# Partition sums of one token's rows in three MLPs: one-column fp32 matmuls instead of two wide passes and a diagonal read-out

### Which function is being tuned?

```python
s0 = relu(x @ swi[0]) @ swo[0]
s1 = relu(x @ swi[1]) @ swo[1]
h = relu(einsum('bsd,bdf->bsf', x, wi[type_label]))      # 512 -> 2048
eo = einsum('bsf,bfd->bsd', h, wo[type_label])           # 2048 -> 512
gate_in = concatenate([eo[:, 0], s0[:, 0], s1[:, 0]], -1)
w = softmax(relu(gate_in @ g1) @ g2, -1)[:, :, None, None]
out = x + eo * w[:, 0] + s0 * w[:, 1] + s1 * w[:, 2]
```

### What does the change do?

The row is no longer split. TensorE takes each 128x128 block of the fp32 row buffer as the stationary matrix and one column of ones as the moving one, four matmuls to a sum, and the sums come out in four PSUM columns with one feature on each partition; VectorE reads them from there. The bank's columns rotate over four places. The row of the first product has two buffers, taken in turn. The last unit's sums, which had this form before, go through the same function.

```diff
-    head_in, head_out, gate_sum = x_prefix[:, 0, 0:512], x_prefix[:, 1, 0:512], x_prefix[:, 2, 0:512]
-    on_diagonal = x_prefix[:, 3, 0:512]
-    sum_hi, sum_lo = x1_hi[:, 0, 0:512], x1_lo[:, 0, 0:512]
+    head_in = (x_prefix[:, 0, 0:512], x_prefix[:, 3, 0:512])
+    head_out, gate_sum = x_prefix[:, 1, 0:512], x_prefix[:, 2, 0:512]
...
-    for u in range(UNITS - 1):
+    for u in range(UNITS):
         SUMS.append(("in", u))
...
+    def sum_block(what):
+        at = K * (SUM_AT[what] % 4)
+        return psum[:, HEAD_BANK, at:at + K]
...
-                if u:
-                    dve.wait_ge(sum_split, SUM_AT["in", u - 1])
-            add_rows(head_in, raw_of(wi_tile(u)), lambda k: x3[:, k, HEAD0:HEAD0 + 1], chunks, True,
+                if u > 1:
+                    dve.wait_ge(sum_done, SUM_AT["in", u - 2])
+            add_rows(head_in[u % 2], raw_of(wi_tile(u)), lambda k: x3[:, k, HEAD0:HEAD0 + 1], chunks, True,
                      head_in_done)
-
-        def split_sum(what, src):
-
-            n = SUM_AT[what]
-            if n > 1:
-                dve.wait_ge(sum_done, n - 1)
-            chain(dve.tensor_copy(sum_hi, src))
-            settled()
-            dve.tensor_tensor(sum_lo, src, f(sum_hi), ALU.subtract).then_inc(sum_split, 1)
-
-        def spread_sum(what, dst):
-
-            n = SUM_AT[what]
-            dve.wait_ge(sum_done, n)
-            diagonals = on_diagonal.rearrange("p (i n) -> p i n", n=P)
-            dve.tensor_tensor(diagonals, psum[:, HEAD_BANK, :].rearrange("p (i n) -> p i n", n=P),
-                              identity[:, :].unsqueeze(1).to_broadcast([P, K, P]), ALU.mult).then_inc(sum_read, 1)
-            dve.wait_ge(sum_read, n)
-            chain(dve.tensor_reduce(dst, diagonals, AX_X, ALU.add))
-            settled()
 
         def head_second(u):
             m, q = divmod(u, QUARTERS)
-            if u < UNITS - 1:
-                spread_sum(("in", u), hid_h[:, :])
-                chain(dve.tensor_scalar(hid_h[:, :], hid_h[:, :], 0.0, None, ALU.max))
-            else:
-                dve.wait_ge(head_h, 1)
-                chain(dve.tensor_scalar(hid_h[:, :], psum[:, HEAD_BANK, 0:FC], 0.0, None, ALU.max))
-            settled()
+            dve.wait_ge(sum_done, SUM_AT["in", u])
+            dve.tensor_scalar(hid_h[:, :], sum_block(("in", u)), 0.0, None, ALU.max).then_inc(sum_read, 1)
+            dve.wait_ge(sum_read, SUM_AT["in", u])
             wait_raw(dve, wo_tile(u))
             if q:
                 dve.wait_ge(head_out_done, u)
+            elif m:
+                dve.wait_ge(sum_done, SUM_AT["out", m - 1])
             add_rows(head_out, raw_of(wo_tile(u)), lambda c: hid_h[:, c:c + 1], range(FC), q == 0, head_out_done)
 
+        def head_output(m):
+
+            dve.wait_ge(sum_done, SUM_AT["out", m])
+            dve.tensor_copy(head_e[:, :], sum_block(("out", m))).then_inc(sum_read, 1)
...
         head_first(0, range(K))
-        dve.wait_ge(head_in_done, 1)
-        split_sum(("in", 0), head_in)
...
             head_first(u, (2, 3))
             hidden_lo(u, 2)
-            if q == 0:
-                spread_sum(("out", m - 1), head_e[:, :])
-            if u < UNITS - 1:
-                dve.wait_ge(head_in_done, u + 1)
-                split_sum(("in", u), head_in)
+            if m and q == 0:
+                head_output(m - 1)
             hidden_lo(u, 3)
             if m and q == 1:
                 head_gate(m - 1)
             head_second(u)
-            if q == QUARTERS - 1 and u < UNITS - 1:
-                dve.wait_ge(head_out_done, u + 1)
-                split_sum(("out", m), head_out)
...
         def head_sum(what):
 
+            kind, at = what
             n = SUM_AT[what]
-            pe.wait_ge(sum_split, n)
+            pe.wait_ge(*((head_in_done, at + 1) if kind == "in" else (head_out_done, (at + 1) * QUARTERS)))
             if n > 1:
                 pe.wait_ge(sum_read, n - 1)
-            pe.matmul(psum[:, HEAD_BANK, :], ones_r[:, :], sum_hi, start=True, stop=False)
-            pe.matmul(psum[:, HEAD_BANK, :], ones_r[:, :], sum_lo, start=False, stop=True).then_inc(sum_done, 1)
...
+            over_partitions(head_in[at % 2] if kind == "in" else head_out, K * (n % 4), K).then_inc(sum_done, 1)
```

More of the change, by code:

```diff
@@ L218, in program @@
     bg_hi, bg_parts, ones_rows = co_lo[0:2, 0, 0:E], co_hi[0:2, 0, 0:E], co_hi[0:2, 1, 0:P]
-    head_in, head_out, gate_sum = x_prefix[:, 0, 0:512], x_prefix[:, 1, 0:512], x_prefix[:, 2, 0:512]
-    on_diagonal = x_prefix[:, 3, 0:512]
-    sum_hi, sum_lo = x1_hi[:, 0, 0:512], x1_lo[:, 0, 0:512]
-    ones, ones_r, identity = sb("ones", [P, P]), sb("ones_r", [P, P], F32R), sb("identity", [P, P])
+    head_in = (x_prefix[:, 0, 0:512], x_prefix[:, 3, 0:512])
+    head_out, gate_sum = x_prefix[:, 1, 0:512], x_prefix[:, 2, 0:512]
+    ones, identity = sb("ones", [P, P]), sb("identity", [P, P])
     half, eps, unread = sb("half", [P, 1]), sb("eps", [P, 1]), sb("unread", [P, 8])
@@ L292, in program @@
     y_group, acc_done = sem("y_group"), sem("acc_done")
-    head_in_done, head_h = sem("head_in_done"), sem("head_h")
-    head_out_done, head_y = sem("head_out_done"), sem("head_y")
-    sum_split, sum_done, sum_read = sem("sum_split"), sem("sum_done"), sem("sum_read")
+    head_in_done, head_out_done = sem("head_in_done"), sem("head_out_done")
+    sum_done, sum_read = sem("sum_done"), sem("sum_read")
     gate_sum_done, hid_done, partial_done, logits_done = sem("gate_sum_done"), sem("hid_done"), sem("partial_done"), sem("logits_done")
@@ L848, in _ @@
         dve.tensor_copy(ones_rows, ones[0:2, :])
-        dve.tensor_copy(ones_r[:, :], ones[:, :])
         chain(dve.tensor_copy(bg_hi, bg_rows))
@@ L1238, in head_second @@
                 dve.wait_ge(head_out_done, u)
+            elif m:
+                dve.wait_ge(sum_done, SUM_AT["out", m - 1])
             add_rows(head_out, raw_of(wo_tile(u)), lambda c: hid_h[:, c:c + 1], range(FC), q == 0, head_out_done)
+        def head_output(m):
+            dve.wait_ge(sum_done, SUM_AT["out", m])
+            dve.tensor_copy(head_e[:, :], sum_block(("out", m))).then_inc(sum_read, 1)
         def head_gate(m):
-            settled()
+            dve.wait_ge(sum_read, SUM_AT["out", m])
             wait_raw(dve, ("g1", m))
@@ L1292, in _ @@
             head_second(u)
-            if q == QUARTERS - 1 and u < UNITS - 1:
-                dve.wait_ge(head_out_done, u + 1)
-                split_sum(("out", m), head_out)
-        dve.wait_ge(head_y, 1)
-        chain(dve.tensor_copy(head_e[:, :], psum[:, HEAD_BANK, 16:16 + K]))
+        head_output(MLPS - 1)
         head_gate(MLPS - 1)
@@ L1641, in between @@
             def between(j, c):
-                if u < UNITS - 1 and (j, c) == (2, 0):
+                if u < UNITS and (j, c) == ((0, 0) if u == UNITS - 1 else (2, 0)):
                     head_sum(("in", u))
-                if u == UNITS - 1 and (j, c) == (0, 0):
-                    last_head_hidden()
                 if u == UNITS - 1 and (j, c) == (1, 3):
-                    last_head_output()
+                    head_sum(("out", MLPS - 1))
                 if u == UNITS - 1 and (j, c) == (3, 1):
```

### What did one profiled run look like?

How to read it: one execution, slowest core, us unless ns; L and a number is a source line. 1 busy time by engine, 2 the same in 40 slices (tenths; PEclk the granted TensorE clock), 3 DMA queues, 4 the chain that set the end, 5 groups by cost and what they waited for, 6 DMA issues and landing times.

```text
span 478.8 us, 4991 instructions; the slowest of 8 cores (466.6 to 478.9 us)
## 1 busy us (share of the span) xinstructions
PE 416.2 (87%) x1960; PEld 346.1 (72%) x1960; DVE 367.0 (77%) x462; ACT 150.3 (31%) x212; POOL 202.9 (42%) x91
## 2 busy tenths in 40 slices
PE   7859999555899269959898989998989899979997
PEld 6647888545899268848686868886868688857886
DVE  5999859999269279983959695799596958994647
ACT  4553542321667312403132232322221423130400
POOL 3914356777317720431607070707081706380300
PEclk9996999877789869979999999999999999998999
DMA  7960201004000002222222222252204222224002
GB/s 189 316 229 2 88 13 77 1 1 137 40 1 3 22 23 88 89 88 92 84 88 88 89 88 89 88 172 92 88 5 171 88 89 88 88 89 175 1 0 88
DMA packets 8798, 40.02 MB, mean 84 GB/s; under 512 B 1226, under 2 KB 2118, under 8 KB 4680
## 3 DMA queue, kind: packets, MB, share of 16 engines
q1 hardware_dynamic: 7448, 30.27, 18.8%
q0 software_dynamic: 1328, 9.44, 5.5%
HBM read 38.13 MB, written 1.05 MB: 82 GB/s over the span
## 4 chain that ended last, share of the span: by engine, by line
PE 46%; DVE 38%; DMA 6%; ACT 4%; issue 4%; POOL 1%; SPq 1%; DVEq 0%; ACTq 0%; POOLq 0%
PE psum L152 14%; PE psum L153 13%; PE psum L154 13%; DVE a_lo L1214 7%; DVE a_hi L1212 6%; DVE x_prefix L1191 4%; DMA temporal<-x 3%; DVE x_prefix L1041 3%; DVE trace L1041 2%; DVE temporal L873 1%; DMA raw<-in_wg 1%; DVE w_lo L879 1%; DVE a_lo L1181 1%; DMA raw<-in_wi,row_at 1%; DVE last_state L1045 1%
## 5 line engine op out<-in xcount | busy, mean ns | idle before, releaser
L152 PE MATMUL psum<-a_hi,w_hi 128*128 128x512 f32 (+4 forms) x572 | 216.1, 378 | 37.2 <-DVE a_lo L1152 13.5
L153 PE MATMUL psum<-a_lo,w_hi 128*128 128x512 f32 (+4 forms) x572 | 214.7, 375 | 0.0
L154 PE MATMUL psum<-a_hi,w_lo 128*128 128x512 f32 (+4 forms) x572 | 213.5, 373 | 0.0
L701 POOL TENSOR_TENSOR w_lo<-raw,w_hi 128x2048 fp32r<-128x2048 f32 (+2 forms) x29 | 133.2, 4601 | 162.6 <-ACT w_hi L476 150.9
L152 PEld LDWEIGHTS psum<-a_hi,w_hi 128*128 128x128 f32 x572 | 114.8, 201 | 58.1 <-issue 13.1
L154 PEld LDWEIGHTS psum<-a_hi,w_lo 128*128 128x128 f32 x572 | 114.7, 200 | 18.2
L153 PEld LDWEIGHTS psum<-a_lo,w_hi 128*128 128x128 f32 x572 | 114.6, 200 | 17.9
L680 ACT ACTIVATE a_hi<-psum 128x512 fp32r<-128x512 f32 x48 | 28.3, 598 | 155.6 <-PE psum L154 155.6
L1181 DVE SCALAR_TENSOR_TENSOR a_lo<-psum,a_hi 128x512 fp32r<-128x512 f32 x48 | 32.8, 688 | 54.5 <-ACT a_hi L680 54.4
L476 ACT ACTIVATE w_hi<-raw 128x2048 fp32r<-128x2048 f32 x27 | 51.5, 1909 | 19.7 <-DMA raw<-in_swi 9.6
L1212 DVE CAST a_hi<-x_prefix 128x512 fp32r<-128x512 f32 x13 | 37.8, 2906 | 0.2
(11 more groups left out here) (208 smaller groups left out, 418.5 us busy)
## 6 DMA issues: line engine op xcount, KB each, us to landing
raw<-in_swi SPq DMA_DIRECT2D x8, 1024.0 KB, 5.0
raw<-in_swo SPq DMA_DIRECT2D x8, 1024.0 KB, 5.0
raw<-in_g SPq DMA_DIRECT2D x3, 1024.0 KB, 4.9
x_prefix<-in_xp SPq DMA_DIRECT2D x4, 256.0 KB, 7.1
raw<-in_wg SPq DMA_DIRECT2D x4, 256.0 KB, 7.8
raw<-in_wg SPq DMA_DIRECT2D x1, 1024.0 KB, 11.9
x<-in_xo SPq DMA_DIRECT2D x1, 1024.0 KB, 14.3
trace<-in_xt SPq DMA_DIRECT2D x1, 1024.0 KB, 16.5
```

What stands on the lines that cost most here:

```text
L152: pe.matmul(out, w_hi, x_hi, start=start, stop=False)
L153: pe.matmul(out, w_hi, x_lo, start=False, stop=False)
L154: return pe.matmul(out, w_lo, x_hi, start=False, stop=stop)
L701: ins = pool.tensor_tensor(w(n)[1][:, chunks], raw_of(n)[:, chunks], f(w(n)[0][:, chunks]), ALU.subtract)
```

### How long did it take before?

| | before |
|---|---|
| median of 3 runs | 485.43 us (483.55 to 487.19) |
| span of the profiled execution, slowest core | 478.9 us (cores 466.6 to 478.9) |
| TensorE busy | 416.2 us, 87% of the span |
| VectorE busy | 367.0 us, 77% |
| GpSimd busy | 202.9 us, 42% |
| ScalarE busy | 150.3 us, 31% |
| mean granted TensorE clock of the dies | 0.939, 0.939 |

### What was expected?

The prediction took TensorE to pace the MLP stage, idle only ahead of row sums: 17.2 us of waits plus 3 us of slow matmuls, minus 4.6 us for dearer sums, is 15.6 us less, 470 us, range 464 to 477.

### Faster or slower?

The edit saved 4.1% of the run time.

| | before | after |
|---|---|---|
| median | 484.97 us (483.55 to 487.19, 4 runs) | 464.79 us (463.37 to 465.54, 4 runs) |
| span of the profiled execution, slowest core | 478.9 us | 463.2 us |
| spans of the eight cores | 466.6 to 478.9 us | 459.9 to 463.2 us |
| VectorE busy | 367.0 us | 274.1 us |
| mean granted TensorE clock of the dies | 0.939, 0.939 | 0.948, 0.945 |

The ratio is 0.9586, 95% interval 0.9542 to 0.9631: 20.2 us faster, near the quick end of what was forecast.

A forecast was written before the change was run, and what follows sets the result against it.

The forecast's parts named there:

- nothing on TensorE's path waits for the diagonal read-out: MLP stage: the diagonal multiply and reduction on VectorE go too, but nothing on TensorE waits for them; no gain counted.
- All eight waits go: Ahead of the first row-sum matmul, TensorE's 8 idle waits for VectorE's split of the row vanish, 17.2 us on the slowest core.
- The split is slow where it meets GpSimd's weight split: VectorE's row split: beside GpSimd the cast averages 3.09 us and the subtraction 2.83, against 0.43 and 0.69 elsewhere.
- Clock lost after the longest waits, 3 us: Matmuls after the two longest waits run at 0.43 us instead of 0.23; about 1.5 us comes back at each.
- The dearer sums cost 4.6 us: On TensorE, four one-column sums take 0.81 us against 0.46 for two wide matmuls; thirteen sums add 0.35 x 13 = 4.6 us.
- The sum on the slowest core, 15.6 us: Total gain on the slowest core: 17.2 + 3 - 4.6 = 15.6 us less, giving 470 us.
- the core with the fewest waits: Another core waits only 9.2 us, but its span is 12 us shorter, so it would end at about the same time.
- The other side: Row accumulations or the last MLP's late gathered weights hold TensorE up instead, dearer sums paid: 490 us; chance of slower 0.02.

### Why was the prediction right, and where its terms were off?

**The main cause.** Before, TensorE stood still ahead of most row sums until VectorE had split the row, 9.7 to 17.5 us a core in the profiled execution, and then ran part of the following matmuls at half speed. The change removes that wait and makes nothing else wait. It was shown by taking one wait out and in: with the split's cast and subtraction put back into the changed kernel and waited for, it took 492.26 us; with the same work put back and not waited for, 464.78 us, the same as the changed kernel's 464.79 us. And the kernel before, with nothing changed but the place at which TensorE takes the sum, 18 matmuls later, took 466.30 us against 483.24 us. That nothing on TensorE's path waits for the diagonal read-out was right too: it is gone in the kernel that took 492.26 us.

**"All eight waits go": right.** After the change the slowest core shows no wait ahead of a sum. The row itself is complete before the third hidden block's low part is written (at 221.94 us in one unit), and TensorE takes its sum some 8 us of matmuls later (at 230.10 us).

**"The split is slow where it meets GpSimd's weight split": right.** The timeline of the kernel before has the three instructions side by side:

```profile
275.48 9.52 POOL L701 TENSOR_TENSOR w_lo<-raw,w_hi 128x2048 fp32r<-128x2048 f32 x2 [15.48 <-ACT w_hi L476]
...
277.02 0.68 DVE L1221 TENSOR_TENSOR x_prefix<-psum,identity 128x512 f32<-128x512 f32 x1
...
278.46 2.10 DVE L1212 CAST a_hi<-x_prefix 128x512 fp32r<-128x512 f32 x1
...
280.59 4.96 DVE L1214 TENSOR_TENSOR a_lo<-x_prefix,a_hi 128x512 fp32r<-128x512 f32 x1
```

The two GpSimd instructions of 4.76 us end at about 280.2 and 285.0 us; the cast ends at 280.56, the subtraction at 285.55, each just behind one of them. The operation at 277.02, with one operand in PSUM, runs through the same stretch in its usual 0.68 us. With GpSimd's subtractions cut to 64 columns, cast and subtraction took 0.44 and 0.69 us every time. The Trainium skill, "SBUF — State Buffer", section "Who interferes with whom", says that VectorE in a two-port mode, which a cast can enter, shares a port pair with GpSimd, and that whoever issues second is blocked for the whole of the other's instruction. It says also that a VectorE instruction with two SBUF inputs contends with a GpSimd instruction that reads SBUF, and one with at most one SBUF input, outside these modes, does not. The trace agrees: the cast took 2.10 us, the subtraction with two SBUF inputs 4.96 us, and the operation with a PSUM operand its usual 0.68 us.

**"Clock lost after the longest waits, 3 us": right in kind and size for the slowest core.** There the granted clock averaged 0.66 over the 5 us around the first long wait, part at the lower level and part at full speed, and behind the wait matmuls at 1.2 GHz followed each other every 0.43 us instead of 0.23. The two spells cost 1.4 us each. On other cores of the same execution the spell behind the first long wait went on for up to 13 matmuls instead of 6. The Trainium skill, "TensorE: Matmul & The Clock Gate", section "What's actually happening", gives 1.2 GHz for an idle array and 2.4 GHz for a busy one; the rows agree, 0.43 us behind the long waits and 0.23 us in dense work.

**"The dearer sums cost 4.6 us": too small, it is 5.7 us.** The prediction counted 0.81 us to the next wide matmul against 0.46 us for the wide pair, but the matmul behind it is late as well, 0.32 us instead of 0.23. So it is 0.44 us a sum and 5.7 us for thirteen. A kernel without waits and with the wide sums confirms it: the kernel before with GpSimd's subtractions cut to 64 columns took 265.6 us from the first sum to the end on its cores at full clock, and the changed kernel takes 271.1 us, 5.5 us more.

**The sum on the slowest core, 15.6 us, was close, in part because its errors cancel.** The prediction added 17.2 us of waits and 3 us of slow matmuls and took off 4.6 us for the dearer sums. From the starts on core 3 the eight gaps, less the usual 0.23 us, are 18.5 us, and slow restarts behind them 3.5 us; less 5.7 us for the sums, 16.3 us should go. Its stage, from the first sum to the end, went from 287.5 to 271.1 us, 16.4 us. So the waits and the slow matmuls were taken 1.8 us too small and the cost of the sums 1.1 us too small. That the core with the fewest waits would end at about the same time as the others was right: it waited 9.7 us (9.2 us after the first wait, which the prediction left out), its stage became 6.0 us shorter, and the stage is now as long on every core, 271.1 to 272.1 us.

**The step that was off: taking one execution's waits for all.** The prediction took 15.6 us, worked out on one execution, from the median of the timed runs, and got 470 us. But the waits depend on how VectorE's two instructions fall against GpSimd's on each core, and the time is that of the unluckiest of eight. The execution that was traced had a slowest span of 478.9 us; executions with spans of 481.1 and 482.4 us took 483.29 and 484.56 us, 2.2 us above the span, so the traced one took some 481 us, about 4 us under the median of 484.97. The after side is tight: the traced execution took 465.54 us with a span of 463.2, and its stage is 271.1 to 272.1 us on every core. 478.9 - 463.2 = 15.7 us, close to the forecast, though the two spans are of different cores: core 3 alone went from 478.9 to 460.7 us, and the 463.2 us are of core 5, whose stage starts latest, at 192.1 us. The other 4.5 us of the 20.2 are most likely longer waits, or longer slow spells behind them, in the other executions of before. That is inferred from their spans and lower clocks (482.4 us at 0.929), not seen, as only one execution was traced.

**The other side did not come.** It was that the row accumulations or the gathered weights would hold TensorE up instead, at 490 us. Row accumulations are still slow at times beside GpSimd (up to 5.00 us for one, against the usual 0.75), but a kernel with 78 us of extra VectorE work kept its 464.78 us, so there is much slack. Nor did gathered weights hold TensorE up.

**Left open.** The changed form may not be the cheapest: with no waits and wide sums the stage took 265.6 us instead of 271.1, but in a kernel that leaves out most of GpSimd's work. No kernel was tried that computes everything, has wide sums and has no waits. And why some cores were granted 0.81 in the run with GpSimd's work cut short is not known.

### What carries over to other kernels?

When the busiest engine stands still ahead of a small side job, look at what it waits for and move or drop that wait; here 15.3 us of waits on 78 us of VectorE work, with the slow matmuls behind them, cost 27 us, and the same work without the wait cost nothing. Compare an instruction's mean with its quickest instance: the cast at 3.09 us on average and 0.43 us at best was being held by another engine. And when a kernel's waits come from a collision in time, spread over cores and executions, one traced execution can give too small a gain, as it did here (15.7 us of 20.2), since the time is that of the unluckiest core; removing the collision narrows the spread as well (466.6 to 478.9 us became 459.9 to 463.2 us).

### What did the hardware show that was not expected?

- A wait of only 1.5 us was followed by matmuls at half speed in four of six cases when a one-column fp32 sum came right behind it (236.34 to 239.33 us, a matmul every 0.43 us); in the kernel before, with wide sums behind the same wait, in none of six. Over all eight cores it was 31 of 48 waits against none of 48. On the slowest core the slow matmuls cost 11.7 us in the kernel with the split put back (299.5 us from the first sum to the end, less 271.1 without waits and 16.7 of gaps), against 3.5 us before. It is the likely reason why that kernel took 492.26 us, 3.3 us more than the 483.24 us of the kernel before plus 5.7 us for its dearer sums.
- With no gap ahead of any sum and GpSimd nearly idle, some cores were granted 0.81 of the clock for 150 to 161 us in the traced execution, 116 matmul records in 30 us instead of 131, while other cores of the same die stood at 1.00; some cores had a mean clock of 0.88 to 0.89 in each of four executions. The changed kernel, as dense, never showed it in four.
- Four one-column fp32 matmuls with their weight loads cost TensorE 0.90 us beyond the usual pace, two 512-column passes 0.46 us.
